# Set-up and first norms moved across the stage borders, and norms centred by TensorE in four 64x64 tiles

### Which function is being tuned?

```python
# 1 cross attention (4 heads) between the two images of a pair
h = group_norm(x); q, k, v = nin([h, cond], W0 / W1 / W2)
x = x + nin(concat(softmax(q_a.k_b/8) v_b, softmax(q_b.k_a/8) v_a), W3)
# 2 layernorm over channels, then a forward and a backward state-space scan
zxbcdt = layernorm(x) @ in_proj
z, xbc, dt = split(zxbcdt)
xbc = silu(conv4(xbc)); y = ssd(xbc, softplus(dt + dt_bias), -exp(A_log)) + D * xh
yg = y * silu(z); x = x + rmsnorm(yg) @ out_proj      # summed over both directions
# 3 layernorm over channels, then the top 2 of 8 experts, softmax gates
t = layernorm(x); logits = t @ router_w + router_b
x = x + sum over the 2 chosen e of gate_e * (t @ expert_w[e] + expert_b[e])
```

### What was edited?

The weights of the scans are prepared by VectorE in sections 17 to 25 of the last attention pair, and the norm of pair 0 is made in its sections 24 to 30. The norms of expert pairs 0 and 1 are made in the scan units 28 and 30. Centring in the scans is one matrix, identity minus average, in four 64x64 tiles, and ScalarE squares and copies the result out of PSUM, where VectorE subtracted the mean from X. In the second half of the columns the tiles swap the images, so that in the expert phase the result lies as X does; the swapped copies of x and y are gone. The z projection takes 64 rows for each half: rows 0 to 63 for the first, and rows 64 to 127 (the copy shifted by one) for the second. The set-up of the expert phase is GpSimd's, and one root of the group norms is ScalarE's.

```diff
+LN_IN = {24: ("mean", 0), 25: ("mean", 1), 27: ("var", 0), 28: ("var", 1)}
+LN_SQUARE_IN, LN_RSTD_IN, LN_TAPS_IN = (25, 26), 29, 30
+SET_IN = (17, 18, 19, 20, 21, 22, 23, 24, 25)
...
                 def body(p, at, prev, more):
                     for t in range(SLOTS):
                         add_sums(p, at, prev, t)
-                        if not prev and t == 2 * GN_SCALE_IN:
-                            root(1, GN_REST)
...
+                        if not more and made is not None and made[0] == "mean":
+                            ln_centre(made[1], at, made)
+                        if not more and sec in SET_IN:
+                            set_up(SET_IN.index(sec))
+                        if not more and sec == LN_TAPS_IN:
+                            ln_taps()
...
+def norm_in(w):
+
+    if w % UNITS_M == 1 and w // UNITS_M + 1 < PAIRS:
+        return w // UNITS_M + 1
+    return {ALL_UNITS - 4: PAIRS, ALL_UNITS - 2: PAIRS + 1}.get(w)
...
                 def ln_mean(pair):
+                    dst = [take(("mean", pair, h)) for h in range(2)]
                     for h in range(2):
-                        pe.matmul(take(("mean", pair, h))[:, :], k.const("ln_avg"), k.X[:, pair, half_cols(h)],
-                                  start=True, stop=True).then_inc(s_full, 1)
+                        for img in range(2):
+                            rows = slice(img * C, (img + 1) * C)
+                            out = rows if h == 0 else slice((1 - img) * C, (2 - img) * C)
+                            mm = pe.matmul(dst[h][out, :], k.centre[rows, rows], k.X[rows, pair % PAIRS, half_cols(h)],
+                                           start=True, stop=True)
+                        mm.then_inc(s_full, 1)
...
                     for h in range(2):
-                        pe.matmul(take(("z", v, h))[:, :], w_z[:, d, :], src(0, h * HALF, HALF),
+                        rows, start = slice(h * C, (h + 1) * C), PAD + h * (1 + HALF)
+                        pe.matmul(take(("z", v, h))[:, :], w_z[rows, d, :], taps[rows, img, start:start + HALF],
                                   start=True, stop=True).then_inc(s_full, 1)
...
-                ln_mean(0)
-                ln_var(0)
                 pe.wait_ge(s_set, N_SET)
                 project(0)
...
                     for h in range(2):
-                        wait_read(act, ("mean", pair, h))
-                        act.activation(ln_buf[:, half_cols(h)], xc[:, half_cols(h)], ACT.Square).then_inc(s_lnsq, 1)
+                        ps = full(act, ("mean", pair, h))
+                        act.activation(ln_buf[:, half_cols(h)], ps[:, :], ACT.Square).then_inc(s_lnsq, 1)
+                        act.activation(xc[:, half_cols(h)], ps[:, :], ACT.Copy).then_inc(*read(("mean", pair, h)))
...
-                def ln_centre(pair):
-                    for h in range(2):
-                        ps = full(dve, ("mean", pair, h))
-                        dve.tensor_tensor(xc[:, half_cols(h)], k.X[:, pair, half_cols(h)], ps[:, :],
-                                          ALU.subtract).then_inc(*read(("mean", pair, h)))
+                def expert_tokens(pair):
+                    dve.wait_ge(s_rstd, pair * 2)
+                    wait_read(dve, ("mean", pair, 1))
+                    dve.tensor_tensor(k.tokens[:, pair - PAIRS, :], xc[:, :], ln_buf[:, :], ALU.mult).then_inc(s_etok, 1)
...
                     for h in range(2):
-                        mm = pe.matmul(route_ps[:, h, :], centre[:, :], k.X[:, p, half_cols(h)], start=True, stop=True)
+                        for img in range(2):
+                            mm = pe.matmul(route_ps[rows(img if h == 0 else 1 - img), h, :], centre[rows(img), rows(img)],
+                                           k.X[rows(img), p, half_cols(h)], start=True, stop=True)
                     mm.then_inc(s_mean, 1)
...
-                pe.wait_ge(s_centre, 1)
-                centred(0)
-                variance(0)
                 router(0)
-                centred(1)
-                variance(1)
+                pe.wait_ge(s_logits_in, 1)
                 router(1)
+                pe.wait_ge(s_set, N_E_SET)
                 transpose_gates(0)
```

More of the change, by code:

```diff
@@ L68, in gate_selector @@
             for e in range(EXPERTS):
-                sel[:, part * 2 * EXPERTS + img * EXPERTS + e, e, img, :] = 1.0
+                for half in range(2):
+                    sel[half, part * 2 * EXPERTS + img * EXPERTS + e, e, img if half == 0 else 1 - img, :] = 1.0
     return sel.reshape(P, -1)
@@ L186, in setup_phase @@
     k.gn_b = keep("gn_b", [P, PAIRS])
+    k.w_z = keep("w_z", [P, 2, D_INNER])
+    k.w_tok = keep("w_tok", [P, 2, 2, D_TOK])
+    k.w_out = keep("w_out", [P, 2, C])
+    k.bias_parts = keep("bias_parts", [P, 2, D_TOK], BF16)
+    k.a_neg = keep("a_neg", [P, 2, M_HEADS])
+    k.skip_diag = keep("skip_diag", [P, 2, M_HEADS, P])
+    k.strict = keep("strict", [P, 2, P], F32R)
+    k.eps = keep("eps", [P, 1])
+    k.centre = keep("centre", [P, P])
+    k.taps = keep("taps", [P, 2, TAPS_W])
     k.w_attn = k.keep_weights(early, "attention_weights", ATTN_PACK)
@@ L219, in projected_in @@
         return "fold", 1
-    if at < len(PROJECT):
-        return (PROJECT[at][0], group + 1, PROJECT[at][1]) if more or group + 1 < GROUPS else None
+    if at < len(PROJECT) and (more or group + 1 < GROUPS):
+        return PROJECT[at][0], group + 1, PROJECT[at][1]
     if group == 0:
@@ L225, in projected_in @@
         return "v", 1, at - len(PROJECT)
+    if not more and sec in LN_IN:
+        return LN_IN[sec]
     return None
@@ L356, in attention_phase @@
         s_olog = sem("s_olog")
+        s_gnlog = sem("s_gnlog")
+        s_set = sem("s_set")
+        s_fold = sem("s_fold")
+        s_aexp = sem("s_aexp")
+        s_centred = sem("s_centred")
+        s_lnsq = sem("s_lnsq")
+        s_lnlog = sem("s_lnlog")
+        s_lnrstd = sem("s_lnrstd")
+        s_top = sem("s_top")
+        s_low_rows = [sem(f"s_low_rows{img}") for img in range(2)]
         GN_FIRST, GN_REST = slice(0, 1), slice(1, PAIRS)
@@ L492, in project @@
                 def project(p, at, use):
-                    if use is not None and use[0] != "fold":
+                    if use is not None and use[0] in ("v", "k", "q"):
                         (values if use[0] == "v" else high)(p, at, use)
+                    if use is not None and use[0] == "var":
+                        ln_log(use[1], at)
                 def leave(p, d):
@@ L519, in body, with ln_square, ln_log, ln_rstd @@
                             reciprocals(p, at, u - 1)
+                        if not prev and sec == GN_ROOT_IN:
+                            act.wait_ge(s_var, 2)
+                            act.activation(gn_log[:, GN_REST], var[:, GN_REST], ACT.Ln).then_inc(s_gnlog, 1)
+                            act.wait_ge(s_gnlog, 1)
+                            act.activation(rstd[:, GN_REST], gn_log[:, GN_REST], ACT.Exp, scale=-0.5).then_inc(s_rstd, 1)
+                        if not more and sec in LN_SQUARE_IN:
+                            ln_square(LN_SQUARE_IN.index(sec))
+                        if not more and sec == LN_RSTD_IN:
+                            ln_rstd()
+                def ln_square(h):
+                    act.wait_ge(s_centred, h + 1)
+                    act.activation(ln_sq[:, half_cols(h)], ln_xc[:, half_cols(h)], ACT.Square).then_inc(s_lnsq, 1)
+                def ln_log(h, at):
+                    ps = full(act, PAIRS - 1, at, ("var", h))
+                    act.activation(ln_sq[:, half_cols(h)], ps[:, :], ACT.Ln, bias=k.eps[:, 0:1]).then_inc(s_lnlog, 1)
+                    act.wait_ge(s_lnlog, h + 1)
+                    act.sem_inc(s_free, 1)
+                def ln_rstd():
+                    act.activation(ln_sq[:, :], ln_sq[:, :], ACT.Exp, scale=-0.5).then_inc(s_lnrstd, 1)
+                    act.activation(a_exp[:, :, :], k.weight("a_log").rearrange("p (d h) -> p d h", d=2), ACT.Exp).then_inc(s_aexp, 1)
                 act.dma_start(k.w_attn[:, :], dram["w_attn"]).then_inc(s_small, 16)
@@ L641, in body @@
                             max_rows(p, at, closing[1])
+                        if not prev and sec in STATS_IN:
+                            pair_mean(1 + STATS_IN.index(sec))
                         if closing == ("gn", 0):
-                            for q in range(1, PAIRS):
-                                pair_mean(q)
                             group_means(1, GN_REST, full(dve, p, at, closing), s_free)
@@ L649, in body, with ln_centre, ln_taps @@
                             scale_and_shift(1, GN_REST)
+                def ln_centre(h, at, use):
+                    ps = full(dve, PAIRS - 1, at, use)
+                    dve.tensor_tensor(ln_xc[:, half_cols(h)], k.X[:, 0, half_cols(h)], ps[:, :], ALU.subtract).then_inc(s_centred, 1)
+                    dve.wait_ge(s_centred, h + 1)
+                    dve.sem_inc(s_free, 1)
```

(48 more changed lines are left out.)

271 lines of the change are left out of this document (129 added, 142 removed).

### Where does the old version spend its time?

The page is one execution under the profiler, slowest core; times in us unless marked ns, Lnnn a source line. Parts: engine busy times, 40 slices in busy tenths (PEclk is TensorE's granted clock), DMA queues, the critical chain, the costliest instruction groups (busy, mean ns, idle before and its releaser), DMA issues. The chain is left out here.

```text
span 2488.2 us, 50428 instructions
## 1 busy us (share of the span) xinstructions
PE 2378.2 (96%) x20744; PEld 1403.0 (56%) x20744; DVE 1625.3 (65%) x2114; ACT 1299.0 (52%) x2024; POOL 1765.8 (71%) x1095
## 2 busy tenths in 40 slices
PE   6989999999999999999999969999999999998698
PEld 3545545545445454445455437778777787787232
DVE  5776676666666766766766535677767766676477
ACT  3545555555555555555555535656665666665221
POOL 3767777777777777777777838777778787786132
PEclk9999999999999999999999979999999999999799
DMA  4000000000000000000000000000000000000021
GB/s 113 1 9 1 1 9 1 1 10 1 1 10 1 9 1 1 9 1 1 9 1 1 1 15 2 11 10 2 11 2 11 10 2 11 2 11 2 18 52 43
DMA packets 8788, 25.29 MB, mean 10 GB/s; under 512 B 1776, under 2 KB 1776, under 8 KB 8560
## 3 DMA queue, kind: packets, MB, share of 16 engines
q1 hardware_dynamic: 8272, 20.75, 3.5%
q10 hardware_dynamic: 288, 1.32, 0.2%
HBM read 11.57 MB, written 4.19 MB: 6 GB/s over the span
## 5 line engine op out<-in xcount | busy, mean ns | idle before, releaser
L436 POOL TENSOR_TENSOR sums<-sums,prob 128x1024 f32<-128x1024 f32 x384 | 921.1, 2399 | 260.7 <-ACT prob L467 229.9
L570 DVE TENSOR_REDUCE half_max<-rows 128x2 f32<-128x1024 f32 x508 | 621.9, 1224 | 360.4 <-PE rows L781 359.1
L467 ACT ACTIVATE prob<-scores 128x1024 f32<-128x1024 f32 x512 | 497.7, 1024 | 412.1 <-PE scores L805 405.0
L820 PE MATMUL o_acc<-prob,v_keys 128*64 128x512 f32 x2048 | 487.1, 597 | 0.0
L1667 POOL TENSOR_TENSOR da_mask<-consts,da_high 128x512 fp32r<-128x512 f32 x256 | 288.1, 1125 | 203.7 <-DVE da_low L1494 129.9
L1667 POOL TENSOR_TENSOR da_mask<-consts,da_low 128x512 fp32r<-128x512 f32 x256 | 307.4, 1201 | 0.0
L820 PEld LDWEIGHTS o_acc<-prob,v_keys 128*64 128x64 f32 x2048 | 142.4, 137 | 255.3 <-issue 228.3
L781 PE MATMUL rows<-k_hi,q_hi 64*128 64x512 f32 x1016 | 232.5, 454 | 20.8 <-DVE half_max L570 20.6
L781 PEld LDWEIGHTS rows<-k_hi,q_hi 64*128 64x128 f32 x1016 | 95.7, 184 | 211.2 <-issue 149.1
L436 POOL TENSOR_TENSOR sums<-prob 128x1024 f32<-128x1024 f32 x64 | 151.6, 2369 | 85.5 <-ACT prob L467 85.5
L805 PE MATMUL scores<-q_hi,k_lo 64*128 64x512 f32 x1024 | 203.5, 393 | 0.0
(11 more groups left out here) (238 smaller groups left out, 3666.1 us busy)
## 6 DMA issues: line engine op xcount, KB each, us to landing
taps<-taps SPq DMA_DIRECT2D x16, 256.0 KB, 2.9
X<-in_x_dram SPq DMA_DIRECT2D x6, 512.0 KB, 10.2
h_cond<-in_L_conv_q_cond_dram SPq DMA_DIRECT2D x16, 128.0 KB, 2.6
x_swap<-X SPq DMA_DIRECT2D x16, 128.0 KB, 2.4
out_dram<-X SPq DMA_DIRECT2D x16, 128.0 KB, 2.3
out_dram<-y_swap SPq DMA_DIRECT2D x16, 128.0 KB, 2.4
X<-in_x_dram SPq DMA_DIRECT2D x4, 256.0 KB, 4.6
h_cond<-in_L_conv_k_a_cond_dram SPq DMA_DIRECT2D x8, 128.0 KB, 2.6
```

The costliest lines, as they stand in the source:

```text
L436: pool.tensor_tensor(sums[:, u % 2, :, :], so_far, prob[:, t % RING, :, :], ALU.add).then_inc(s_sum, 1)
L467: act.activation(prob[:, t % RING, :, :], scores[t % 2][:, :, :], ACT.Exp, scale=float(C) ** -0.5).then_inc(s_exp, 1)
L570: dve.tensor_reduce(half_max[:, u % 2, :, i // 2, i % 2], rows_at(p, r)[:, :, :], AX_X, ALU.max).then_inc(s_rows_free, 1)
L820: mm = pe.matmul(o_acc[head_rows(x), :], v_keys[:, 1 - m, b, h * C:(h + 1) * C], prob[:, t % RING, x, :], start=(b == 0), stop=(b == STEPS ...
```

### How long did it take before?

| | before |
|---|---|
| median time | 2489.86 us |
| profiled execution: time, span | 2490.3 us, 2488.2 us |
| mean granted TensorE clock | 0.979 of full |
| TensorE busy | 2378.2 us, 96% |
| GpSimd busy | 1765.8 us, 71% |
| VectorE busy | 1625.3 us, 65% |
| ScalarE busy | 1299.0 us, 52% |

### Did it help?

New time over old: 0.9866, so faster.

The changed kernel takes 2456.15 us (median of 4 runs, 2454.33 to 2458.0) against 2489.43 us of the kernel before, measured beside it: ratio 0.9866, 95% interval 0.9849 to 0.9883. That is 33 us less; forecast were 52 to 53 us, with 2424 to 2453 us as the range. The profiled execution spans 2455.1 us.

A forecast was written before the change was run, and what follows sets the result against it. TensorE was taken to bound the scans (busy 99.33 of 100 us), a chain through several engines and a DMA the borders. Terms 16 - 3 + 21 + 16 + 3 = 53 us took 2489.86 to 2437 us, range 2424 to 2453.

The forecast's parts named there:

- First border, removed: Between attention and scans: weight preparation and first norm leave the 16.9 us before the first z projection; 16 us off.
- First border, the work moved into the last attention pair: Last attention pair: four matmuls and some 30 small VectorE operations, mostly in slack, give 3 us back.
- the ways to the other side: Slower, chance 0.02: 64-row matmuls not overlapping, set-up stalling last-pair row maxima, norms delaying last scan units; 2500 us.
- Second border: Scans to experts: router of pair 0 starts at once, second norm no longer delays gates and transposes; 21 us off.
- Scans, the z projection: Scans: two 128-row matmuls per unit become two 64-row ones side by side; 32 units give 16 us.
- The price of 0.50 us: Scans: busy time taken for one z projection matmul, 60.0/121; over 32 units it gave 16 us.
- Scans, the centring: Scans: centring in four overlapping tiles saves one matmul of 0.47 us for seven pairs, 3 us.
- Scans, the two added norms: Scans: the two norms added there cost 2 x 1.4 = 3 us.
- Experts after the first result: Expert phase: six centrings save 6 x 0.47 = 3 us.

### Why was the prediction wrong?

The direction was right and 33 of 53 us came, with 2456.15 us 3 us over the top of the range of 2424 to 2453. The main cause of the measured gain is the border between scans and experts. With the norms of the first two expert pairs put back into the expert block, the changed kernel took 2471.69 us, 15.5 us more: 22.0 us lost at the border and 6.9 gained in the scans. Smaller parts stand beside it.

**First border, removed (forecast -16 us): right.** The first z projection stands 0.95 us after the start of the scan block, 16.96 before: -16.0 us.

**First border, the work moved into the last attention pair (forecast +3 us, "mostly in slack"): this step failed, one of two that each missed about 10 us.** The last pair grew by 14.2 us in the profiled execution, 12.6 to 13.0 us in three other kernels with the same work there, so the border was worth only 2 to 3 us net by the traces. VectorE did have idle time in that pair (30.92 us busy of 47.42 in slots 34 to 52, where most of the work went), but in small pieces between row maxima that TensorE waits for, and beside GpSimd at work on 2.4 us additions. TensorE's waits for row maxima in these slots grew from 0.9 to 5.8 us. That the set-up might stall the row maxima the prediction had named among the ways to the other side; in the sum it had no price. Moved behind the last row maximum, the same set-up let the kernel take 2451.47 us, 4.7 less, with the slots down from 56.45 to 50.20 us. With GpSimd's additions cut to 8 columns beside it and nothing moved, the kernel took 2452.15 us, the slots 51.12. The slots took 47.42 us before the change, so of 9.0 us lost 5.3 go when VectorE's instructions are no longer held up next to GpSimd's; that is an upper bound for the moved ones, as one sum that was held up by 2.0 us before the change too is freed with them. What is left, 3.7 us there and 3.6 us in the rest of the pair, is put down to the set-up's own length and the norm with its four matmuls (no run takes the norm out alone); with the set-up moved away, TensorE was busy for 2.4 us more in the slots than before the change. That order of size the prediction had for the whole. A row of the border gave the lengths alone (0.17 us for the negation, 128x8), and they were carried over to a place where GpSimd is at work, where the same instruction took 2.22 us. The trace of the kernel before had the sign of it: one sum of two 128x512 tiles of SBUF took 1.72 to 2.66 us in the attention pairs, a like one with an operand in PSUM 0.68 us.

The Trainium skill, page "SBUF — State Buffer", section "SBUF: two separate sides", states that VectorE and GpSimd share a pair of SBUF ports, and that where a VectorE instruction in a 2-port mode, or with two SBUF inputs, meets one of GpSimd, the one that starts first holds the pair for its whole length while the other blocks. The trace agrees: what was held were copies, casts, products with a scalar and sums or products of two SBUF operands (0.17 to 2.22 us, 0.55 to 2.39 us), while the row maxima took 1.21 to 1.23 us throughout these slots. The runs show the holding up and that shorter additions remove it; that a port is the reason is the page's statement.

**Second border (forecast -21 us): right in kind, small by 4.7 us.** Measured -25.7 us from the block's start to the first result. The norms are 22.0 of it, as said; 3.7 us are the rest: set-up on GpSimd, four tiles and the missing swapped copies, not told apart. The clock is in it too. From the block's start to the first result TensorE was busy for 40.26 us at a mean granted clock of 0.70 before, and for 24.06 us at 0.78 after.

**Scans, the z projection (forecast -16 us): this step failed too.** With the z projection put back over 128 rows, the kernel took 2461.91 us, 5.8 more, of them 4.5 in the scans, and only 2.8 of these in the six steady pairs of images. The price of 0.50 us was that of one instruction of a group in which every float32 matmul has two (the program has 64 of these, the trace 128), so by the prediction's own way of counting it should have been 32 us, and the miss was still larger than it looks. The tiles do overlap: four instructions of z took 1.30 us to the next work in place of 1.73. Three things keep the saving small. The loads of the second tile's weights put it 0.24 to 0.37 us behind the first; the weight loads at either side of the group are no longer hidden, 0.1 us each; and in one unit of four the second half waits for its bank (the part of PSUM that it writes) until 1.43 us after the start, where it waited until 1.53 before, so that this unit's group is no shorter (2.48 us against 2.49). The saving in a steady pair of four units is 0.51 us.

The Trainium skill, page "TensorEngine Tiling (Array Packing)", section "Restrictions and Gotchas", says that different row tiles write to different PSUM banks. The halves had a bank each before the change too, so this cost no bank here; but tiles side by side want both banks free at the start, and where the second is free only at 1.43 us nothing overlaps. In all the z group waits 2.4 us for VectorE to read a bank, 3.5 us before.

**Scans, the centring (forecast -3 us): wrong in sign.** TensorE's slot for it fell from 1.81 to 1.02 us, but the matmuls of the segment sums behind it went from 2.04 to 2.79 us, since they need a bank that ScalarE now frees with a second pass (4.4 us of waits for its copy). A pair was 0.2 us longer with it, the doubled number of copies into the taps included. ScalarE had idle time (59.32 us busy of 100 before the change), but what counts is when its copy ends.

**Scans, the two added norms (forecast +3 us): too low, 6.9 us measured.** Each is 1.02 and 1.32 us of matmuls, again 0.75 us more in the segment matmuls and 0.3 us behind the variance. The forecast had counted one instruction for each matmul.

**Experts after the first result (forecast -3 us): right in size,** -3.3 us. That the six centrings are the cause no run shows; the swapped copies went from there too.

**Not in the sum: the group norms in the first pair, -5 us.** With GpSimd's root and the old places put back the first pair took 185.40 us in place of 180.12 and the kernel 2460.12 us. The mechanism is in part that of the last pair with the sign turned: short VectorE instructions ahead of row maxima, held up by GpSimd (2.36 and 2.24 us for 128x7, where the changed kernel has 2.18 and 0.23), besides a wait of 1.24 us for GpSimd's root that is gone. The seven aggregations, which no longer stand together, may have their part too; that is not told apart. The two long instructions were to be seen in the trace of the kernel before.

The sum of the measured parts is -5.9 + 14.2 - 16.0 + 3.5 - 25.7 - 3.3 = -33.2 us; -5.9 are the first pair and what stands ahead of the last one.

### What carries over to other kernels?

Idle time of an engine is no price list for work moved there: price a moved instruction by a row from the place where it will run, with the neighbours that it will have, and ask which instruction stands behind it in the same stream and who waits for that one. For a chain at a border the place behind the last thing that anyone waits for is better than the first gap. When a matmul is cut into tiles side by side, look at when each tile's output bank comes free and what its weight loads hid behind before; count instructions, not matmuls, when taking a price from a group's busy time.

### What did the runs show of the hardware?

- VectorE's instructions on SBUF were stretched beside GpSimd's 2.4 us additions, up to the length of one addition, however small they were: 128x8 from 0.17 to 2.22 us, 64x4 from 0.15 to 2.34 us, and eight of 128x128 in a row took 10.07 us, 1.65 us where GpSimd stood idle. Not all were: of the eight, four took 2.36 to 2.42 us. The reductions out of PSUM (1.23 us) and the small one out of SBUF behind them (0.17 us) were not.
- Two z projections in row tiles of 64x128 overlap, but in the steady units the second starts 0.24 to 0.37 us after the first, and 0.1 us is lost at each change between tiled and full matmuls.
- A float32 matmul of 512 columns stands in the trace as two instructions, 0.43 us from start to start at the high clock, each.
- The same code took 57.94 us in one execution, with the granted clock at its lower level for a short stretch (0.97 in the mean), and 56.42 to 56.48 us in three kernels with the same work. The clock fell from 2.4 to 1.2 GHz at about 1382.1 and rose at about 1385.5; before it fell TensorE had been idle for 1.8 us up to 1381.65, and it was busy without a gap from there until it rose. Why only one execution fell, no run tells.
